# Ten dense steps of a graph kernel moved from its first part to its last, beside the gathers there

## The chip, the cores and the metric

One Trainium2 chip, one NeuronCore. The metric is the device time of one execution in microseconds (us), as the median of several runs. TensorE is PE in the profile, VectorE DVE, ScalarE ACT, GpSimd POOL and SyncE SP.

## The reference

Two graph layers run over 100,000 node rows of 128 floats and 25,000 edges sorted by destination. Both are residual, and each normalises and clips its input first. Cut to what matters (h is a row of the node table x):

```python
h = relu(layernorm(x))
# layer 0: attention over edges, 8 heads, then a gate, a norm and a feed-forward
att = softmax over the edges of one dst of ((h[src]Wk).(h[dst]Wq)/4 + w*W_dis)
he = segment_sum(att * (edge_attr_128 Wv), dst)
beta = sigmoid([he, h, he - h] W_beta)
y = beta*h + (1-beta)*he
x = x + layernorm(relu((layernorm(y)*g + b) W_ff1) W_ff2 + y)
# layer 1: continuous-filter convolution
h = relu(layernorm(x));  hh = h w_in + b_in
Wij = (ssp(edge_attr_32 w_f1 + b_f1) w_f2 + b_f2) * edge_weight
agg = segment_sum(hh[dst] * Wij, src)
x = x + ssp(agg w_o1 + b_o1) w_o2 + b_o2
```

A node with no edge as destination has he = 0, and one with no edge as source has agg = 0. For most nodes, then, the result is a plain dense function of the node's own row.

## The kernel before

The kernel has three parts.

**The first part** is one software-pipelined walk. It has 98 dense steps (names that begin with d_) and 49 edge steps (f_). A dense step takes 1,024 node rows as a 128 x 1024 tile through everything that a node without edges needs, and SP stores them to `out`. The edge step, one for every two dense steps, takes 512 edges: POOL gathers their source and destination rows (L488, eight gathers of 128 rows), the other engines make the attention logits, a running maximum, a running sum of exponentials and a running weighted sum (three scans on DVE), and SP spills the results. In the same part ACT's queue clears the table `agg` with 51 writes of 512 KB (L857).

`walk` gives every engine its own list of pieces (kind, lag, step). At tick n an engine does, in the order of its list, each step at index n - lag; EACH is one for each tick, SPARSE one for two ticks. Engines meet only at semaphores. The edge pieces have lags 2 to 12, the dense ones 0 to 5.

The dense step on each engine: DVE has three sets of four bn_stats (L733, L748, L806), a maximum (L741), a reduction (L755), two additions from PSUM (L795) and 13 small operations on 128 x 8; POOL has three operations on 128 x 1024 (`d_products` L595, `d_base` L602, `d_sum` L611); ACT has 16 activations of 128 x 128 (L926, L962), two pairs from PSUM (L942) and two copies (L934); PE transposes (L1027), multiplies up (L1039) and down (L1052) for two halves.

The edge step on PE, DVE and ACT uses three PSUM banks twice: the transposes and the products (`f_transposes`, `f_products`) write the same banks as `f_spreads`. So `f_transposes` waits for `f_q_done` of two groups before, which `f_sums` signals on DVE at L725. PE's order is spreads(g), transposes(g+2), products(g+2), logits(g+2), spreads(g+1).

**The second part** (b_) walks the 49 groups of 512 edges backwards, puts the corrected rows of nodes that are destinations over those in `out` (L492), and adds the messages into `agg` (L1227 on `agg`). An engine leaves this part at `edges_over`; POOL alone also waits for its own transfers.

**The third part** (c_) has for each group four gathers from `agg` on POOL (L488), the two products with PE, ACT and DVE (L1720, L1617, L1725, L1619 to L1625, L1467, L1731, L1477), and four scatter-adds of 128 rows into `out` (L1227). Since two tiles of a group may touch one row, they go in pairs: a pair waits until both scatter-adds of the pair before have landed. POOL's order is a pair, two gathers of the group three ahead, a pair, two gathers:

```python
walk(pool, EG, [(SOLO, 3, c_store(0)), (SOLO, 3, c_store(1)), (OCTO, 0, c_gather(0)), (OCTO, 0, c_gather(1)),
                (SOLO, 3, c_store(2)), (SOLO, 3, c_store(3)), (OCTO, 0, c_gather(2)), (OCTO, 0, c_gather(3))],
```

Of the kernel before, what the change touches and what calls it, by code (L numbers as in the profile page):

```python
# [20 lines left out]
class Groups:  # L21


    def __init__(self, every, slots):
        self.every, self.slots = every, slots
# [38 lines left out]
def walk(eng, ticks, pieces, parts=(1,), a_round=U, depth=5):  # L64
# [5 lines left out]
    first = -(-reach // a_round)  # L70
    rounds = (ticks - 1) // a_round

    def peeled(n):
        for kind, lag, step in pieces:
            if 0 <= n - lag < ticks and (n - lag) % kind.every == 0:
                step(At(0, (n - lag) // kind.every, 0, kind.slots, lambda c: c, lambda c, parts: 16 * parts * c))

    if rounds <= first:
        for n in range(ticks + last):
            peeled(n)  # L80
# [19 lines left out]
    for n in range(rounds * a_round, ticks + last):  # L100
        peeled(n)


EACH = Groups(1, U)
SPARSE = Groups(2, U)
SOLO = Groups(1, 1)
OCTO = Groups(1, 8)
ROUND = 8

# [17 lines left out]
def build(nc, x, x_pairs, attrT, fT, w_col, w_row, src_col, dst_col, idx_table, src_row, dst_table,  # L127
# [9 lines left out]
    assert GROUPS == SPARSE.every * EG  # L137
# [17 lines left out]
    lead_dram = nc.dram_tensor("lead_dram", [EG * P, T], I32, kind="Internal").ap()  # L155

    ctx = ExitStack()
    with ctx:
# [132 lines left out]
        zeros = sb("zeros", [P, ZERO_PIECE])  # L291
        consts_loaded, made, sp_passed, pool_passed, pe_passed, made_too, c_dve, c_act, c_pe, zeroed, agg_zero, c_centred = sems(
# [29 lines left out]
        ROOM = 46 * 1024  # L322
# [142 lines left out]
        def nodes_stored(eng):  # L465

            eng.wait_ge(agg_zero, 16 * -(-TABLE // ZERO_PIECE))
            all_of(eng, f_q_out, EG)
            all_of(eng, f_xd_out, EG)
            all_of(eng, d_stored, GROUPS)  # L470
# [6 lines left out]
        def node_rows(dram, at):  # L477
            at = min(at, N - RD) if isinstance(at, int) else at
            return dram[bass.ds(at, RD), :].rearrange("(p j) d -> p j d", j=TD)
# [16 lines left out]
        wb_b_pairs = wb_row[:].rearrange("p (a d b) -> p a d b", a=1, b=1).to_broadcast([P, PAIRS, D, 2])  # L496

        with nc.Block() as block:
            @block.sync
            def _(sp):  # L500
# [33 lines left out]
                def d_load(a):  # L534
                    k, at = a.slot(U), a.row(sp, P)
                    held(sp, sp_passed, d_v_done, a.done(U))
                    held(sp, sp_passed, d_xc_done, a.done(U))
                    sp.dma_start(d_x[:, k], col_of(x_pairs, at)).then_inc(d_loaded[k], 16)

                def d_store(a):  # L540
                    k, at = a.slot(U), a.row(sp, RD)
                    held(sp, sp_passed, d_out_done, a.done())
                    if isinstance(at, int) and at > N - RD:
# [1249 lines left out]
```

## Time and profile before

| | us |
|---|---|
| median of 3 runs | 3183.18 (3182.23 to 3183.44) |
| the profiled execution, its device time | 3187.79 |
| its span, first to last instruction | 3186.1 |
| busy in the span: PE, DVE, ACT, POOL | 2311.3, 2330.0, 2271.8, 2286.1 |
| first part, to the last dense or edge work | 0 to 1678.6 |
| second part, to the last scatter-add's landing | 1682.3 to 2526.2 |
| third part | 2526.5 to 3186.1 |

Each engine is busy some 72% of the span, but the parts differ: in the first three engines are near full, in the third only POOL is. Shares over the whole span say little here; the stages have to be read one by one.

### The profile page before, as it was taken

Reading aid. Unit: us, or ns where it says so; the run is one execution under the profiler, and the core shown is the slowest. Engines: PE = TensorE matmul, PEld = TensorE weight load, DVE = VectorE, ACT = ScalarE, POOL = GpSimd, SP = SyncE. Lnnn points to the kernel's source line nnn. Section 1 sums busy time; section 2 is a strip of 40 time slices with the busy share of each in tenths; the row PEclk is TensorE's granted clock in tenths of the full one; section 3 lists DMA queues with packets and bytes.
Section 4 is the critical chain, followed back from the end, with each engine's and each line's share of the span. In section 5 each row is a group of like instructions: output and inputs, shape, how many; then the busy total and the mean of one; then the engine's idle time right before and its main releaser. Section 6 shows DMA issues by size and latency. Waiting matters only on the chain. (4 is left out here: it accounts for less than half of the span.)

```text
span 3186.1 us, 46739 instructions
## 1 busy us (share of the span) xinstructions
PE 2311.3 (73%) x9810; PEld 1500.4 (47%) x9810; DVE 2330.0 (73%) x6398; ACT 2271.8 (71%) x5933; POOL 2286.1 (72%) x1538
## 2 busy tenths in 40 slices
PE   3898888888888888888875888888888443333332
PEld 2555555555555555455543666666666322222221
DVE  6899999999999999999977999899997111111111
ACT  3898988988988889888966888888887222222221
POOL 4777776767777677776732788778787688888886
PEclk9998989888998989989876787777777555555555
DMA  6643333333333323333314455555543233333332
GB/s 231 237 156 115 104 115 101 104 109 97 114 101 110 108 92 113 103 115 101 104 64 126 93 96 96 95 95 95 94 85 47 20 31 30 31 30 31 30 30 26
DMA packets 230361, 292.65 MB, mean 92 GB/s; under 512 B 112663, under 2 KB 139502, under 8 KB 230120
## 3 DMA queue, kind: packets, MB, share of 16 engines
q1 hardware_dynamic: 140784, 200.68, 20.7%
q0 software_dynamic: 81536, 62.77, 15.1%
q10 hardware_dynamic: 7800, 26.96, 2.1%
q14 instruction: 209, 1.71, 0.2%
q8 instruction: 32, 0.52, 0.1%
HBM read 155.25 MB, written 136.74 MB: 92 GB/s over the span
## 5 line engine op out<-in xcount | busy, mean ns | idle before, releaser
L1052 PEld LDWEIGHTS bank<-w_c,room 128*128 128x128 f32 x3136 | 454.2, 230 | 173.2 <-issue 117.9
L488 POOL DMA_INDIRECT room<-in_x_dram,room x392 | 451.0, 1151 | 104.9 <-issue 95.7
L1052 PE MATMUL bank<-w_c,room 128*128 128x128 f32 x3136 | 489.8, 321 | 48.6 <-DVE room L795 25.3
L611 POOL TENSOR_TENSOR room<-room 128x1024 f32<-128x1024 f32 x98 | 231.7, 2365 | 254.3 <-ACT room L962 252.5
L1039 PE MATMUL bank<-room,w_c 128*128 128x512 f32 x784 | 393.0, 625 | 0.0
L962 ACT ACTIVATE room<-room 128x128 f32<-128x128 f32 x784 | 328.6, 491 | 82.5 <-DVE room L823 82.4
L1227 POOL DMA_INDIRECT agg<-room x196 | 319.8, 1632 | 86.3 <-issue 58.9
L1227 POOL DMA_INDIRECT out_dram<-room x196 | 317.1, 1618 | 73.8 <-issue 57.4
L595 POOL TENSOR_TENSOR room<-room,wb_row 128x1024 f32<-128x1024 f32 x98 | 228.8, 2335 | 150.9 <-DVE room L741 149.9
L926 ACT ACTIVATE room<-room 128x128 f32<-128x128 f32 x784 | 319.3, 495 | 2.6 <-issue 2.6
L1617 ACT ACTIVATE room<-bank 64x512 f32<-64x512 f32 x49 | 29.0, 591 | 393.2 <-PE bank L1720 393.2
L492 POOL DMA_INDIRECT out_dram<-room x196 | 231.6, 1181 | 105.3 <-issue 59.6
L1467 DVE SCALAR_TENSOR_TENSOR room<-room,ssp_b 128x512 f32<-128x512 f32 x49 | 36.9, 752 | 309.7 <-ACT room L1625 309.7
L488 POOL DMA_INDIRECT room<-agg,room x196 | 205.2, 1047 | 62.3 <-issue 55.9
L942 ACT ACTIVATE room<-bank 128x512 f32<-128x512 f32 x392 | 209.0, 584 | 37.7 <-PE bank L1039 23.5
L602 POOL TENSOR_TENSOR room<-room,c_row 128x1024 f32<-128x1024 f32 x98 | 235.4, 2402 | 0.0
L1731 PE MATMUL bank<-w_o_sb,room 128*128 128x128 f32 x392 | 101.6, 441 | 168.2 <-DVE room L1467 168.2
L1027 PE MATMUL bank<-ident,room 128*128 128x128 f32 x784 | 137.5, 302 | 107.3 <-ACT room L926 61.6
L1731 PEld LDWEIGHTS bank<-w_o_sb,room 128*128 128x128 f32 x392 | 87.2, 327 | 244.5 <-DVE room L1467 193.8
L1663 PEld LDWEIGHTS bank<-w_c,room 128*128 128x128 f32 x784 | 162.5, 316 | 74.9 <-issue 70.0
L1039 PEld LDWEIGHTS bank<-room,w_c 128*128 128x128 f32 x784 | 147.2, 210 | 106.0 <-issue 106.0
L1720 PE MATMUL bank<-ident,room 128*64 128x128 f32 x196 | 50.9, 415 | 200.9 <-DMA room<-agg,room 200.9
(207 smaller groups left out, 6118.3 us busy)
## 6 DMA issues: line engine op xcount, KB each, us to landing
room<-in_x_pairs_dram SPq DMA_DIRECT2D x98, 512.0 KB, 4.2
out_dram<-room SPq DMA_DIRECT2D x98, 512.0 KB, 3.0
agg<-zeros ACTq DMA_DIRECT2D x50, 512.0 KB
xd_dram<-room SPq DMA_DIRECT2D x49, 264.0 KB, 2.2
room<-xd_dram SPq DMA_DIRECT2D x49, 264.0 KB, 4.4
room<-in_attrT_dram SPq DMA_DIRECT2D x49, 256.0 KB
q_dram<-room SPq DMA_DIRECT2D x49, 256.0 KB, 4.3
room<-q_dram SPq DMA_DIRECT2D x49, 256.0 KB, 3.2
```

What stands on the lines that cost most here:

```text
L488: pool.indirect_dma_start(to, None, dram, bass.IndirectOffsetOnAxis(ap=index, axis=0), bounds_check=last_row, oob_is_err=False).then_inc(s ...
L492: pool.indirect_dma_start(dram, bass.IndirectOffsetOnAxis(ap=index, axis=0), rows, None, bounds_check=last_row, oob_is_err=False).then_inc ...
L595: pool.tensor_tensor(by_pair(d_prod), by_pair(d_v[:, a.slot(U)]), wb_b_pairs, ALU.mult).then_inc(d_prod_done, 1)
L602: pool.tensor_tensor(d_xc[:, k].rearrange("p (q t d) -> p q t d", q=PAIRS, t=2), by_node(d_x[:, k]), c_b_pairs, ALU.add)\
L611: pool.tensor_tensor(d_out[:, k], d_out[:, k], d_xc[:, k].rearrange("p (j d) -> p j d", j=TD), ALU.add)\
L926: last = act.activation(d_un[:, j], node(d_v[:, a.slot(U)], j), ACT.Identity, bias=d_shift_u[:, s, j:j + 1], scale=d_rinv[:, s, j:j + 1])
L942: last = act.activation(d_rz[:, e * H2 + h], bank[:, D_Z + h], ACT.Relu)
L962: last = act.activation(d_out[:, k, j], node(d_y[:, s], j), ACT.Identity, bias=d_shift_y[:, s, j:j + 1], scale=d_ry[:, s, j:j + 1])
L1039: last = pe.matmul(bank[:, D_Z + h], w1_c[:, h * P:(h + 1) * P], d_unT[:, e], start=True, stop=True)
L1052: last = pe.matmul(tiles(D_O)[:, j], d_rz[:, e * H2 + h, j * P:(j + 1) * P], w2_c[:, h], start=(h == 0), stop=(h == H2 - 1))
L1227: pool.indirect_dma_start(dram, bass.IndirectOffsetOnAxis(ap=index, axis=0), rows, None, bounds_check=last_row, oob_is_err=strict, compute ...
L1731: last = pe.matmul(tiles(C_O)[:, j], c_ssp[:, j * P:(j + 1) * P], w_o2_sb[:], start=True, stop=True)
```

## The change

The last 10 dense steps leave the first part, which then has 88 (EARLY). In their place ACT's queue writes a huge value (3e38) over those 9,888 rows of `out`, one write of 512 KB in each of the first ten ticks. The ten steps run between the second part and the scatter-adds of the third. There POOL's three operations of a dense step are DVE's, and a fourth is added: SP loads the rows as they stand in `out`, DVE adds 3e38 to the shift of rows that were put already, and a minimum keeps those. POOL meanwhile issues 116 of the 196 gathers (29 groups, AHEAD), waits until the ten late steps are stored, and then runs the scatter-adds with one gather behind each pair instead of two; the last 9 groups have none. `agg`'s rows now have a place for all 49 groups in SBUF. The pieces of the third part are written out without a loop. SP's small loads of indices for each group become two loads for all.

```diff
-                walk(pool, GROUPS, [(SPARSE, 3, f_gathers((4, 5, 6, 7))), (EACH, 0, d_products), (EACH, 2, d_base),
+                walk(pool, EARLY, [(SPARSE, 3, f_gathers((4, 5, 6, 7))), (EACH, 0, d_products), (EACH, 2, d_base),
...
                 def zero_piece(a):
 
+                    if a.m < LATE and isinstance(a.rounds, int):
+                        skip, rows = late_rows(a.m)
+                        act.dma_start(rows, unwritten[skip:P, :].rearrange("p (j d) -> p j d", j=TD)).then_inc(agg_zero, 16)
...
+                edges_over(sp)
+                sp.dma_start(c_idx[:], idx_table[:, 0:EG * T].rearrange("p (g t) -> p g t", t=T)).then_inc(c_ready, 16)
+                sp.dma_start(c_lead[:], lead_dram.rearrange("p (g t) -> p g t", t=T)).then_inc(c_ready, 16)
...
+                unrolled(LATE, [(EACH, 0, d_load), (EACH, 4, d_load_old), (EACH, 6, d_store)])
...
-                all_of(pool, b_put, EG, T)
                 for landed in b_added:
                     pool.wait_ge(landed, 16 * EG)
...
+                unrolled(-(-AHEAD // 2), [(EACH, 0, c_gathers)])
+                all_of(pool, b_put, EG, T)
+                all_of(pool, d_stored, LATE)
...
+                        if AHEAD * T + 2 * a.m + j < EG * T:
+                            c_gather(AHEAD * T + 2 * a.m + j)
...
+                unrolled(EG, [(SOLO, 0, c_store(0)), (SOLO, 0, c_store(1)), (SOLO, 0, c_gather_later(0)), (SOLO, 0, c_store(2)),
+                              (SOLO, 0, c_store(3)), (SOLO, 0, c_gather_later(1))])
...
+                    dve.tensor_tensor(d_out[:, k], d_out[:, k], d_old[:, a.slot(2)], ALU.min).then_inc(d_out_done, 1)
+
+                unrolled(LATE, [(EACH, 0, d_stats), (EACH, 4, d_stats_of_y), (EACH, 4, d_spread_of_y), (EACH, 0, d_clipped),
+                                (EACH, 0, d_products), (EACH, 0, d_stats_of_v), (EACH, 3, d_sums(0)), (EACH, 0, d_dots),
+                                (EACH, 4, d_shift_of_y), (EACH, 1, d_gates), (EACH, 2, d_base), (EACH, 5, d_sum),
+                                (EACH, 5, d_unless_put), (EACH, 1, d_shift), (EACH, 3, d_sums(1))])
```

The late steps' waits between engines are those of the early ones.

## Rows read from the trace of the kernel before

**Rows 1.** The page's PE clock in 40 slices, in tenths.

```profile
PEclk9998989888998989989876787777777555555555
```

**Rows 2.** Windows: us; busy of PE, PEld, DVE, ACT, POOL; clock, DMA share, GB/s.

```profile
400.00:800.00 400.00, 346.23 (x1458) 212.75 (x1457) 370.74 (x1002) 355.92 (x936) 284.48 (x171) 0.90 0.34 105
1660.00:1680.00 20.00, 9.66 (x11) 2.86 (x10) 9.14 (x12) 2.41 (x3) 0.00 (x0) 0.50 0.07 30
2700.00:3000.00 300.00, 117.71 (x317) 63.64 (x318) 46.63 (x136) 71.22 (x115) 244.26 (x183) 0.50 0.31 30
```

**Rows 3.** One line, 700 to 1600 us: count; min/median/max ns; first to last start.

```profile
L755 DVE TENSOR_REDUCE room<-room x55: 1199/1211/1220, 705.5 to 1594.3; 128x8 f32<-128x1024 f32 x55
```

**Rows 4.** Timeline, end of the first part: start, length, what, [idle before].

```profile
1638.14 1.12 PE L1015 MATMUL bank<-room,head_to 8*128 8x512 f32 x2
...
1647.96 0.69 DVE L725 TENSOR_TENSOR room<-room,bank 128x512 f32<-128x512 f32 x1
...
1648.80 1.94 PE L992 MATMUL bank<-ident,room 128*128 128x128 f32 x8 [7.82 <-DVE room L725]
...
1655.98 0.69 DVE L676 TENSOR_TENSOR room<-room,bank 128x512 f32<-128x512 f32 x1 [5.86 <-ACT room L883]
...
1662.27 1.91 PE L1017 MATMUL bank<-room,head_to 8*128 8x512 f32 x2
...
1666.26 0.69 DVE L725 TENSOR_TENSOR room<-room,bank 128x512 f32<-128x512 f32 x1
```

**Rows 5.** Timeline of the first part: an ACT wait beside the writes of its queue.

```profile
126.50 1.09 ACT L942 ACTIVATE room<-bank 128x512 f32<-128x512 f32 x2 [1.11 <-issue]
```

**Rows 6.** Timeline: end of the second part, a gather, first c_ matmul, first scatter-add.

```profile
2503.98 0.39 ACT L1606 ACTIVATE room<-bank 128x256 f32<-128x256 f32 x1 [5.97 <-PE bank L1707]
...
2531.87 0.99 POOL L488 DMA_INDIRECT room<-agg,room  x1 [0.30 <-issue]
...
2533.14 1.03 PE L1720 MATMUL bank<-ident,room 128*64 128x128 f32 x4 [29.28 <-DMA room<-agg,room]
...
2544.51 1.62 POOL L1227 DMA_INDIRECT out_dram<-room  x1 [2.54 <-DVE room L1477]
```

**Rows 7.** The page's DMA issues: count, KB each, median us to landing.

```profile
room<-in_x_pairs_dram SPq DMA_DIRECT2D x98, 512.0 KB, 4.2
```

**Rows 8.** Timeline and groups by line and shape, DVE in the first part.

```profile
28.97 1.40 DVE L733 BATCH_NORM_STATS2 room<-room 128x6 f32<-128x256 f32 x4
...
L795 DVE TENSOR_TENSOR room<-room,bank 128x512 f32<-128x512 f32 x96 | 65.3, 680 | 0.0
L741 DVE TENSOR_TENSOR room<-room 128x1024 f32<-128x1024 f32 x49 | 59.8, 1220 | 0.0
L772 DVE TENSOR_TENSOR room<-room 128x8 f32<-128x8 f32 x48 | 8.1, 168 | 1.7
```

**Rows 9.** Timeline: the same 16 matmuls of a dense half at two clocks.

```profile
1447.76 2.05 PE L1052 MATMUL bank<-w_c,room 128*128 128x128 f32 x16
...
1454.70 3.78 PE L1052 MATMUL bank<-w_c,room 128*128 128x128 f32 x16
```

**Rows 10.** Gathers of the first part: by line (mean ns), and min/median/max ns.

```profile
L488 POOL DMA_INDIRECT room<-in_x_dram,room x196 | 226.8, 1157 | 52.4 <-issue 47.4 <-ACT room L962 4.3
L488 POOL DMA_INDIRECT room<-in_x_dram,room x392: 992/999/1902, 44.8 to 1621.4; - x196
```

**Rows 11.** Timeline, third part: first scatter-adds of successive pairs, two gathers between.

```profile
2564.05 1.62 POOL L1227 DMA_INDIRECT out_dram<-room  x1 [0.30 <-issue]
...
2570.57 1.62 POOL L1227 DMA_INDIRECT out_dram<-room  x1 [0.30 <-issue]
```

**Rows 12.** Timeline, end: pairs with no gather between.

```profile
3172.76 1.54 POOL L1227 DMA_INDIRECT out_dram<-room  x1 [2.59 <-DMA out_dram<-room]
3174.60 1.54 POOL L1227 DMA_INDIRECT out_dram<-room  x1 [0.31 <-issue]
...
3178.78 1.54 POOL L1227 DMA_INDIRECT out_dram<-room  x1 [2.65 <-DMA out_dram<-room]
```

More of the change, by code:

```diff
@@ L70, in walk @@
     first = -(-reach // a_round)
+    most = max(kind.count or ticks for kind, _, _ in pieces)
     rounds = (ticks - 1) // a_round
@@ L74, in peeled @@
         for kind, lag, step in pieces:
-            if 0 <= n - lag < ticks and (n - lag) % kind.every == 0:
+            if 0 <= n - lag < (kind.count or ticks) and (n - lag) % kind.every == 0:
                 step(At(0, (n - lag) // kind.every, 0, kind.slots, lambda c: c, lambda c, parts: 16 * parts * c))
     if rounds <= first:
-        for n in range(ticks + last):
+        for n in range(most + last):
             peeled(n)
@@ L99, in walk, with unrolled @@
                             lambda c, n, table=sixteens: table[c, n]))
-    for n in range(rounds * a_round, ticks + last):
+    for n in range(rounds * a_round, most + last):
         peeled(n)
+def unrolled(ticks, pieces):
+    for n in range(ticks + max(lag for _, lag, _ in pieces)):
+        for kind, lag, step in pieces:
+            if 0 <= n - lag < ticks:
+                step(At(0, n - lag, 0, kind.slots, lambda c: c, lambda c, parts: 16 * parts * c))
 EACH = Groups(1, U)
-SPARSE = Groups(2, U)
+SPARSE = Groups(2, U, 98)
 SOLO = Groups(1, 1)
@@ L496, in build, with dense_on_sync, d_load, d_store @@
         wb_b_pairs = wb_row[:].rearrange("p (a d b) -> p a d b", a=1, b=1).to_broadcast([P, PAIRS, D, 2])
+        def dense_on_sync(sp, late=False):
+            def d_load(a):
+                k, at = a.slot(U), (EARLY + a.m) * P if late else a.row(sp, P)
+                held(sp, sp_passed, d_v_done, a.done(U))
+                held(sp, sp_passed, d_xc_done, a.done(U))
+                sp.dma_start(d_x[:, k], col_of(x_pairs, at)).then_inc(d_loaded[k], 16)
+            def d_store(a):
+                k = a.slot(U)
+                if late:
+                    skip, rows = late_rows(a.m)
+                    sp.wait_ge(d_out_done, a.done())
+                    sp.dma_start(rows, d_out[skip:P, k]).then_inc(d_stored[k], 16)
+                    return
+                at = a.row(sp, RD)
+                held(sp, sp_passed, d_out_done, a.done())
+                sp.dma_start(out[bass.ds(at, RD), :].rearrange("(p j) d -> p j d", j=TD), d_out[:, k]).then_inc(d_stored[k], 16)
+            return d_load, d_store
@@ L1152, in rstd_of_rows, with batch_of @@
             return xs[:, T * D + 3 * T:T * D + 4 * T]
[L1154 to L1157 removed]
+        def batch_of(group):
+            return 0 if group < AHEAD else 1 + (group - AHEAD) // BATCH
+        edges_end = taken[0]
+        taken[0] = after_edges
+        c_idx = fsb("c_idx", [P, EG, T], I32)
+        c_lead = fsb("c_lead", [P, EG, T], I32)
```

556 lines of the change are left out of this document (308 added, 248 removed).

## The prediction

> **What bounds the kernel now.** I read the slices of the page first: the clock row falls in two steps, from nine tenths to seven and to five [rows 1], so there are three parts with three limits. The windows say which engine each leans on. In the first part DVE is busy 370.7 of 400 us, ACT 355.9, PE 346.2; in the third POOL 244.3 of 300 and nothing else over 118 [rows 2]. Then the stretches one by one.
>
> First part: DVE's reduction comes once in a dense step; 55 of them from 705.5 to 1594.3 [rows 3] make (1594.3 - 705.5) / 54 = 16.46 us a tick, 32.9 us for two dense steps and one edge step. DVE sets it.
>
> Third part: a pair of scatter-adds with two gathers behind it comes every 2570.57 - 2564.05 = 6.52 us [rows 11], POOL never waiting, only issuing. The first is at 2544.51 [rows 6], the last pair at 3178.78 [rows 12], 97 pairs later: 634.3 us, 6.54 each. Pairs at the very end, with no gather between, come every 3178.78 - 3172.76 = 6.02 us, and POOL waits 2.6 us for the landing of the pair before [rows 12]. So the gathers are not worth their 1.0 + 0.3 us each here [rows 6]: taking both out of a pair gives 0.52 us, since a wait stands behind them.
>
> **Term 1, the dense steps leave the first part.** Ten ticks now hold edge work only, five groups. What was 5 x 32.9 us becomes five periods of the edge chain alone, and that is no sum of engine times: `f_transposes` must wait for `f_sums` of two groups before, over the shared PSUM banks. The end of the first part shows the loop nearly bare [rows 4]: DVE's L725 ends at 1648.65, PE's transposes start at 1648.80 after 7.8 us of idleness, L676 follows at 1655.98, the spreads end at 1664.18, the next L725 ends at 1666.95. One turn is 18.3 us. Bounds: a 512-column pair of matmuls took 1.12 us at 1638.14 and 1.91 at 1662.27 (with a clock of 0.50 in 1660 to 1680 [rows 2]). With all of the turn at the upper of TensorE's two levels (2.4 GHz, a granted clock of 1) I work out 14.2 (three spreads 2.7 less, transposes 0.9 less, and 0.5 of waits on an ACT still busy with dense work), with all at the lower (1.2 GHz) 21 (products and logits some 3.5 more, less that ACT wait). I take the turn seen, 18.3: gain 5 x (32.9 - 18.3) = **-73 us**, bounds -93 and -59. POOL's 30 operations and SP's 20 transfers go with the steps; neither was the limit. The drain behind the last dense tick is as before.
>
> **Term 2, the fill of `out`.** Ten more 512 KB writes in ACT's queue, ahead of its work in ticks 0 to 9. Beside four such writes ACT idled 1.11 us [rows 5]; a fifth costs at most that per tick, 11 in all, and nothing where DVE is late anyway: **+2**, bounds 0 and 11. The extra memset and the larger table of indices lie beside the first loads: 0; were that cover gone, 1 us.
>
> **Term 3, when the scatter-adds can begin.** Before: 2544.51. After, two things must be over.
>
> The gathers: POOL's last add of the second part still sets 2526.5 as their start. 116 at 0.99 + 0.30 us [rows 6] are 151, end 2678. In the first part, beside a busy DVE, the same instruction has a mean of 1.157 [rows 10]; the late steps keep DVE as busy, so I take 116 x 1.457 = 169, end 2695.5.
>
> The late steps: SP may issue the loads as soon as ACT's L1606 of 2503.98 is done [rows 6], with 4.2 us to landing [rows 7]: start 2509.5. DVE's work of a late step: three bn_stats sets at 1.40, maximum 1.22, reduction 1.21 [rows 3, 8], two additions of which each delays the next by 0.62, thirteen small ones at 0.17 with their waits 3.2 [rows 8]: 11.1. The four operations on 128 x 1024 that DVE takes on were 2.4 us on POOL; on DVE the like one is 1.22 [rows 8]: 4.9. Two small ones more: 0.4. Sum 16.4. PE's loop of a step (four blocks of matmuls, two sets of transposes, two pairs of activations, the halves sharing banks) is some 12.6 us at the upper clock and 18.2 at the lower, from 2.05 and 3.78 us for one block [rows 9]; between the clocks DVE mostly sets the time. I take 17.0 a step, bounds 16.0 and 18.2 plus 2 for waits that the two orders add. Ten: 170; behind the last step's DVE work its chain runs alone, +7; then the first group of the third part, whose ACT work stands behind the last dense activations: from transposes to result before it was 2544.5 - 2533.1 = 11.4 us [rows 6], of which some 3.5 lie beside the last sum and minimum: +7.8. In all 2509.5 + 184.8 = 2694.
>
> Both come out together, near 2696: **+151.5 us**. Bounds: 2680 (gathers at 1.29, PE quick), +135.5; and 2717 (20 a step), +172. The new wait of POOL for the late stores has all 196 scatter-adds and 80 gathers queued behind it; DVE, ACT and PE can run four groups into the third part and then stand.
>
> **Term 4, the scatter-adds.** 80 pairs with one gather behind them, 17 with none. One gather (1.3 us) fits into the 2.6 of idleness, so both kinds should take the landing-bound 6.02 to 6.1. 97 x 6.06 = 588 against 634.3: **-46**, bounds -50 (all at 6.02) and -8 (80 pairs stay at 6.5). The c_ chain of a group took some 10 to 11.4 us, below two pairs' 12.1.
>
> **Sum.** -73 + 2 + 151.5 - 46 = **+34.5**, on the profiled execution 3186.1 to 3220.6 of span. Its device time 3187.8 is 4.6 above the median; on the median 3183.2 + 34.5 makes **3217 us**. The reason in one line: a dense step gives 7 us where it leaves and costs 17 where it goes, and the gathers that lie beside it were worth 0.5 us a pair where they stood.
>
> **A rule that speaks of this.** The row first: gathers of the first part go from 0.99 to 1.90 us at the longest, one in four above 1.4, beside DVE operations with two inputs in SBUF [rows 10]. The Trainium skill (GPSIMD Engine Reference, Specifications) says that GpSimd shares its SBUF interfaces with VectorE and contends with DVE instructions in a two-port mode or with two SBUF inputs. By it the moved operations, all with two SBUF inputs, work against the gathers that they run beside, and the sum would be by 1.457 a gather as taken; without it 2694 instead of 2695.5.
>
> **Rivals.**
> (a) The clock stays up (faster). If TensorE were granted the upper level in the edge tail and in the late steps, term 1 is -93 and term 3 the gathers' +135.5, with -49 for the pairs: -7, **3176**. For: in the first part the clock is 0.90 with PE as busy as it would be in the late steps at the lower level. Against: the tail row is at 0.50 with PE idle half the time [rows 2]. It decides where the turns are down at 14.3 us and the first scatter-add into `out` starts before 2600 in the trace after.
> (b) The gathers become the bound: at the longest row, 1.90 + 0.30, 116 take 255 us and the first scatter-add comes 86 us later than forecast: **3303**. For: DVE has nine long two-input operations a step. Against: the median is 0.999.
> (c) One gather is not hidden: pairs stay at 6.5, +37: **3254**. Against: 2.6 us of idleness at the end.
> (d) Nothing measurable: the tail at 14.5 us a turn (-92), late steps at 16.0 and gathers at 1.29 (+140), with +2 and -46 some **3187**. For: each is a bound above. Against: all three have to fall together.
> (e) The late steps at 20 to 21 us, the two in-order lists adding waits: **3238 to 3245**.
>
> **How the numbers follow.** Forecast 0.56, (e) 0.12, (c) 0.06, (b) 0.06, (a) 0.10, (d) 0.10. Range 3184 to 3252: it takes in the bounds of terms 1 and 3 upward, (e), most of (d), and leaves (a), (b) and most of (c) out. A difference of 0.2% (6.4 us) is what a measurement can tell from none. Faster by more: 0.10, from (a). Within: 0.10, from (d). Slower: 0.80.
>
> **What would show it.** In the profile after: five turns of L725 some 18 us apart with L755 absent between, the first part ending near 1608; L755 again ten times, 17 us apart, from some 2440; the first scatter-add into `out` near 2625 (2696 less 71); pairs every 6.05 us; POOL's idleness before L1227 put down to the DMA. Wrong if the turns are under 15 or the late steps under 15.5, if the first scatter-add comes before 2600, or if pairs keep 6.5.

## The result and the profile after

The changed kernel takes 3221.51 us (median of 4, 3215.69 to 3224.73) against 3182.89 in the same comparison: ratio 1.0119, 95% interval 1.0106 to 1.0132. Between the medians that is 38.6 us. The profiled execution took 3223.0 us with a span of 3221.3, 35.2 us above the span of before, which was profiled in an execution some 5 us above its median. The stages below are read from profiled executions.

The page's TensorE clock in 40 slices, the span's busy totals, and windows (us; busy of PE, PEld, DVE, ACT, POOL; clock, DMA share, GB/s) of the edge tail, the late steps (with the end of the second part, then alone) and the third part:

```profile
PE 2304.5 (72%) x9810; PEld 1500.5 (47%) x9810; DVE 2367.3 (73%) x6458; ACT 2277.1 (71%) x5933; POOL 2219.1 (69%) x1509
...
PEclk9998899999899988897667777777767855555555
...
1500.00:1600.00 100.00, 68.07 (x130) 25.65 (x129) 57.81 (x120) 40.77 (x82) 31.23 (x30) 0.67 0.18 59
2430.00:2550.00 120.00, 70.44 (x335) 49.76 (x336) 111.86 (x277) 77.78 (x215) 87.17 (x76) 0.80 0.37 109
2460.00:2595.00 135.00, 90.00 (x464) 64.07 (x462) 119.43 (x289) 101.91 (x271) 106.20 (x95) 0.90 0.39 116
2700.00:3000.00 300.00, 127.18 (x375) 74.72 (x373) 48.76 (x156) 83.57 (x135) 210.79 (x152) 0.54 0.27 28
```

The clock row shows a new bump of seven to eight tenths at the slices where the late steps lie; before, those slices stood at seven and then five [rows 1]. DVE is the full engine there, 111.86 of 120 us; POOL is busy with gathers for 87.17. From 2460 on the granted clock is 0.90: the late steps ran mostly at the upper of the two levels.

The dense reduction over two stretches (one line; count, min/median/max ns, first to last start), steps 44 to 88 of the first part, then its first 44:

```profile
L592 DVE TENSOR_REDUCE room<-room x45: 1194/1211/1219, 714.2 to 1435.8; 128x8 f32<-128x1024 f32 x45
...
L592 DVE TENSOR_REDUCE room<-room x44: 1201/1211/1224, 26.9 to 714.2; 128x8 f32<-128x1024 f32 x44
```

The 44th stands at 714.2, against 705.5 before [rows 3]: the first part is 8.7 us late already while its work is the same. It is still 8.9 us late at the 80th. At the 88th it is 5.7 (1430.1 before), but that is not the lateness shrinking. Steps 80 to 82, before and after:

```profile
L755 DVE TENSOR_REDUCE room<-room x3: 1201/1212/1215, 1298.0 to 1332.8; 128x8 f32<-128x1024 f32 x3
...
L592 DVE TENSOR_REDUCE room<-room x3: 1201/1211/1215, 1306.9 to 1339.3; 128x8 f32<-128x1024 f32 x3
```

Two steps take 34.8 us before and 32.4 after. Before, such a long pair comes once in eight steps (again from 1430.1 to 1464.8). By the code of `walk` that is where a new round of its loop begins; with 88 steps the loop ends at step 80, with 98 at step 96. So the 80th step is the last that can be compared one to one, and what is won behind it belongs to the steps that left.

Where the dense steps are gone, the turn of the edge chain:

```profile
1557.00 0.69 DVE L982 TENSOR_TENSOR room<-room,bank 128x512 f32<-128x512 f32 x1
...
1557.84 1.94 PE L1089 MATMUL bank<-ident,room 128*128 128x128 f32 x8 [2.91 <-DVE room L982]
...
1568.27 1.12 PE L1112 MATMUL bank<-room,head_to 8*128 8x512 f32 x2
1569.23 1.02 PE L1113 MATMUL bank<-room,head_to 8*128 8x512 f32 x2
1570.09 1.28 PE L1114 MATMUL bank<-room,head_to 8*128 8x512 f32 x2
1574.34 1.94 PE L1089 MATMUL bank<-ident,room 128*128 128x128 f32 x8 [2.97 <-DVE room L982]
```

L982 is L725 of before. The loop is the one of [rows 4], transposes behind the sums and sums behind the spreads. A turn is 1574.34 - 1557.84 = 16.5 us, and in this one the spreads took 3.1 us, where those of the turn in [rows 4] took 5.5. L982 starts at 1505.47, 1524.13, 1540.57, 1557.00, 1573.51 and 1589.95: one turn of 18.7 us, whose spreads took 5.5 us, and four of 16.4 to 16.5, with spreads of 3.7, 3.4, 3.1 and 4.5 us. So the spreads are not the turn alone: these four agree although their spreads do not.

The end of the late steps and the start of the third part, on all engines:

```profile
2594.01 1.22 DVE L1583 TENSOR_TENSOR room<-room 128x1024 f32<-128x1024 f32 x1
...
2616.38 1.00 POOL L504 DMA_INDIRECT room<-agg,room  x1 [0.31 <-issue]
2618.84 0.18 DVE L1595 RECIPROCAL room<-room 128x4 f32<-128x4 f32 x1 [23.61 <-DMA room<-agg,room]
...
2618.86 1.06 PE L1863 MATMUL bank<-ident,room 128*64 128x128 f32 x4 [33.24 <-DMA room<-agg,room]
...
2628.20 1.13 DVE L1608 TENSOR_SCALAR room<-bank,room 128x128 f32<-128x128 f32 x4 [2.17 <-PE bank L1874]
...
2630.24 1.61 POOL L1334 DMA_INDIRECT out_dram<-room  x1 [12.86 <-DVE room L1608]
```

The last minimum ends at 2595.2, the last of 116 gathers starts at 2616.38, and only then, when all have landed, does any work on the gathered rows begin: DVE has been idle for 23.61 us and TensorE for 33.24. `batch_of` gives groups 0 to 28 one number, so one semaphore, and `c_up` and `c_hidden` of group 0 wait on it for the gathers of all 29. The first scatter-add is 12.86 us behind the end of the last gather: a landing of 1.5 us and the whole chain of 11.4 us.

Pairs in the third part, with one gather in the gap:

```profile
2636.31 1.58 POOL L1334 DMA_INDIRECT out_dram<-room  x1 [1.20 <-DMA out_dram<-room]
2638.19 1.54 POOL L1334 DMA_INDIRECT out_dram<-room  x1 [0.30 <-issue]
2640.04 1.07 POOL L504 DMA_INDIRECT room<-agg,room  x1 [0.30 <-issue]
2642.29 1.58 POOL L1334 DMA_INDIRECT out_dram<-room  x1 [1.18 <-DMA out_dram<-room]
```

2642.29 - 2636.31 = 5.98 us, where [rows 11] had 6.52, and POOL now waits 1.2 us for a landing in each.

So the 35.2 us are made up like this, each from four instants that both profiles show (end of the first part, first c_ gather, first scatter-add into `out`, end of the span):

```
                                        before    after    difference
end of the first part                  1678.56  1602.25    -76.3
to the first c_ gather                   847.98   848.49     +0.5
first c_ gather to first scatter-add      17.97   179.50   +161.5
first scatter-add to the end             641.6    591.1     -50.5
span                                    3186.1   3221.3    +35.2
```

### The profile page after: what moved, and what is told of

It reads as the page before. It is cut to its first block and busy times, and to the rows that moved or that the text cites. A ratio compares the mean times of both kernels' runs of the same rounds, so it can differ in the third digit from the quotient of the medians.

```text
span 3221.3 us, 45246 instructions
## 1 busy us (share of the span) xinstructions
PE 2304.5 (72%) x9810; PEld 1500.5 (47%) x9810; DVE 2367.3 (73%) x6458; ACT 2277.1 (71%) x5933; POOL 2219.1 (69%) x1509
## 5 line engine op out<-in xcount | busy, mean ns | idle before, releaser
L780 PEld LDWEIGHTS bank<-w_c,room 128*128 128x128 f32 x3136 | 446.0, 226 | 211.3 <-issue 110.1
L780 PE MATMUL bank<-w_c,room 128*128 128x128 f32 x3136 | 481.7, 317 | 87.1 <-DVE room L632 43.6
L1334 POOL DMA_INDIRECT out_dram<-room x196 | 306.0, 1561 | 180.1 <-DMA out_dram<-room 129.9
L557 POOL TENSOR_TENSOR room<-room 128x1024 f32<-128x1024 f32 x88 | 208.1, 2365 | 222.3 <-ACT room L738 221.2
L1608 DVE TENSOR_SCALAR room<-bank,room 128x128 f32<-128x128 f32 x196 | 55.2, 344 | 347.9 <-DMA out_dram<-room 313.2
L508 POOL DMA_INDIRECT out_dram<-room x196 | 233.5, 1191 | 107.4 <-issue 55.0
L541 POOL TENSOR_TENSOR room<-room,wb_row 128x1024 f32<-128x1024 f32 x88 | 206.0, 2341 | 134.9 <-DVE room L578 134.0
L504 POOL DMA_INDIRECT room<-agg,room x196 | 215.6, 1100 | 65.2 <-issue 65.2
L548 POOL TENSOR_TENSOR room<-room,c_row 128x1024 f32<-128x1024 f32 x88 | 211.4, 2402 | 0.0
L1801 PEld LDWEIGHTS bank<-w_c,room 128*128 128x128 f32 x784 | 163.4, 318 | 74.8 <-issue 69.8
L755 PEld LDWEIGHTS bank<-ident,room 128*128 128x128 f32 x784 | 96.1, 153 | 215.4 <-ACT room L710 108.5
```

The source lines that it names most:

```text
L504: pool.indirect_dma_start(to, None, dram, bass.IndirectOffsetOnAxis(ap=index, axis=0), bounds_check=last_row, oob_is_err=False).then_inc(s ...
L508: pool.indirect_dma_start(dram, bass.IndirectOffsetOnAxis(ap=index, axis=0), rows, None, bounds_check=last_row, oob_is_err=False).then_inc ...
L548: pool.tensor_tensor(d_xc[:, k].rearrange("p (q t d) -> p q t d", q=PAIRS, t=2), by_node(d_x[:, k]), c_b_pairs, ALU.add)\
L557: pool.tensor_tensor(d_out[:, k], d_out[:, k], d_xc[:, k].rearrange("p (j d) -> p j d", j=TD), ALU.add)\
L755: last = pe.transpose(bank[:, D_TR, j * P:(j + 1) * P], d_un[:, e * T + j], ident[:])
L780: last = pe.matmul(tiles(D_O)[:, j], d_rz[:, e * H2 + h, j * P:(j + 1) * P], w2_c[:, h], start=(h == 0), stop=(h == H2 - 1))
```

## The experiments

Each kernel was run on some chip beside the kernel before, whose median lay between 3185.7 and 3190.7 us in these comparisons (3182.9 above), so times are compared by ratio. A reading of a stage is of one execution, and much the same code does not always take the same time: from the end of the first part to the first c_ gather it was 844.8 to 852.1 us in the twelve profiles. "Pair" is a pair of scatter-adds of the third part.

**One: is it the shared semaphore?**

```diff
-            return 0 if group < AHEAD else 1 + (group - AHEAD) // BATCH
+            return sum(group >= b for b in (4, AHEAD, AHEAD + BATCH, AHEAD + 2 * BATCH))
```

> Edit: the gathers of the first four groups count on a semaphore of their own, those of groups 4 to 28 on another; nothing else is changed. Theory (batch): in the changed kernel nothing of the third part begins before the last of the 116 gathers has landed, because all 29 groups share one semaphore; TensorE starts at 2618.9 and the first scatter-add at 2630.2, though the late steps end near 2596. With the split the first group's chain (11.4 us) runs between the last late step (2595) and the last gather (2617), and the first scatter-add comes right behind the last gather's issue, at 2618 to 2619: 11 to 12 us earlier, pairs unchanged at 5.99, so the time is 11 to 12 us below the changed kernel (ratio to the kernel before 1.0075 to 1.0085). Rival (late steps): the late steps and their last store are the bound, as my prediction had it jointly; then the first scatter-add stays near 2630 and the time is unchanged (1.012). Second rival: the chain run beside the gathers slows them (a gather beside two-input VectorE operations takes up to 1.9 us and not 1.0), which gives back up to 5 us: 6 to 8 us below the changed kernel.

Measured: 3212.0 us, ratio 1.0074 (1.0058 to 1.0091), span 3211.9. TensorE's c_ transposes by line, and POOL where the gathers end:

```profile
L1863 PE MATMUL bank<-ident,room x196: 272/421/422, 2585.4 to 3145.4; 128*64 128x128 f32 x196
```

```profile
2615.76 1.00 POOL L504 DMA_INDIRECT room<-agg,room  x1 [0.30 <-issue]
2617.06 1.61 POOL L1334 DMA_INDIRECT out_dram<-room  x1 [0.30 <-issue]
```

The third part's work now begins at 2585.4, among the late steps' last, its first result starts at 2600.7, and the first scatter-add is issued 0.30 us behind the last gather: 164.8 us behind the first gather and not 179.5. Of these 14.7 us the span shows 9.4; the first gather came 1.5 us later in this execution, behind a second part 1.7 us longer, and the pairs took 6.03 us and not 5.99 (97 of them: 3.8 us). Not all of the 14.7 is the semaphore either: the gathers took 164.5 us and not 166.6, because POOL in the changed kernel stands 3.28 us before the 114th gather, which the profile puts down to no wait (the same stop is in three other kernels below, and not in this one). 12.6 us are the landing and the chain. The batch theory holds. The late steps are not the bound in the changed kernel: the gathers are, with the landing and the chain behind them.

**Two: how far below the gathers do the late steps end?** With 25 groups ahead and the batches of seven left as they are, which was tried first and expected some 22 us below the changed kernel, the kernel never ends and has no time: group 39 waits for its batch of groups 39 to 45, whose last gather POOL issues behind pairs of group 41. So the batches were cut anew. Two kernels with fewer groups ahead, the first four groups on their own semaphore in both. Where more than one gather a gap is needed, the first `TWO` gaps take two. The batches must be small enough that the last gather of a batch is issued before the batch's first scatter-add; their first groups are in `FIRST`. From the sixth batch on they count on top of semaphores that the second part has used and is done with.

```diff
-AHEAD = 29
+AHEAD = 26        # second kernel: 16
+TWO = 0           # 40
+FIRST = (4, 26, 35, 43, 47)       # (4, 16, 31, 41, 46, 48)
...
+            return sum(group >= b for b in FIRST)
...
+                        start = AHEAD * T + gap + min(gap, TWO)
+                        for i in range(start, min(start + (2 if gap < TWO else 1), EG * T)):
+                            c_gather(i)
```

> Edit: as e1 (first four groups on a semaphore of their own), and 26 groups' gathers ahead, not 29; the other 92 gathers go one in each gap of the third part, in batches small enough for that. Theory (gathers ahead bound down to where the late steps end): 12 gathers of 1.42 us less, so the first scatter-add falls from 2617.1 by 17 us to 2600, where the late steps and the first group's chain end too (first result in e1 at 2600.7, last minimum stored by about 2598); a gather in a gap costs nothing, since a wait for a landing fills it. Time 14 to 17 us below e1: 3195 to 3198, ratio to the kernel before 1.003 to 1.004. Rival (a gather put into the gaps costs its 0.5 us in the pairs that had none, 12 of them): 3201 to 3204. Rival (late steps bound already): no gain on e1.

> Edit: as e5, but only 16 groups' gathers (64) ahead; 132 are left, two in each of the first 40 gaps and one in the next 52. Theory (late steps bound here, 14.75 us each): the 64 gathers are issued by about 2545, and the first scatter-add still waits for the late steps' stores and the first group's chain, at 2600 to 2603, no earlier than in e5; the 40 gaps with two gathers cost 0.5 us each (6.52 against 5.99), +20 us. Time about 20 us above e5, 3215 to 3220, ratio 1.010 to 1.011. Rival (the gathers alone set the start): the first scatter-add falls by 40 x 1.42 = 57 us to 2545 and the time to 3160. Rival (late steps run quicker once POOL has stopped issuing gathers beside them, since POOL and VectorE hold each other up): first scatter-add some 5 to 10 us earlier than in e5.

Measured: with 26 groups 3204.31 us, ratio 1.0053 (1.0036 to 1.007); with 16 groups 3225.31 us, ratio 1.0113 (1.0093 to 1.0134). POOL in the second:

```profile
2547.58 1.00 POOL L505 DMA_INDIRECT room<-agg,room  x1 [0.30 <-issue]
2609.02 1.62 POOL L1340 DMA_INDIRECT out_dram<-room  x1 [60.44 <-DVE room L1616]
```

The 64 gathers are over at 2548.6 and POOL stands for 60.44 us behind the late steps and the first chain. From first gather to first scatter-add it is 152.9 us, and 150.7 with 26 groups, where POOL waits 1.53 us for the chain. So some 151 to 153 us is what ten late steps and the first chain need, and 104 gathers fill it; the 12 beyond that cost 14 us. With 26 groups the first scatter-add came near where it was expected, the time did not, 0.2% below the first experiment's and not 0.5: the pairs took 6.09 us on the mean and not 6.03, 6 us over 97. Twelve more pairs have a gather, which by the table further down is worth half a microsecond in all. The median pair with a gather is 6.03 us in both kernels; the mean is up because 13 pairs took over 6.25 us, one of them 7.01, where the first experiment has three such pairs. Why there are more of them these runs don't tell.

From the first dense reduction to the last minimum the kernel with 26 groups has 2439.2 to 2595.2, 156.0 us, with gathers beside nearly all of it, and that with 16 groups 2444.3 to 2600.2, 155.9 us, with POOL silent for the last 50. The third rival of the second kernel, that the late steps gain 5 to 10 us where POOL is silent, falls. A smaller price could hide: these 50 us are mostly the end of the last steps, in which DVE is not full, and from the last reduction to the last minimum it was 46.0 us there against 47.0 with gathers beside it (46.2 in the changed kernel).

**Three: are the late steps really free behind the gathers, and what does a step earn in the first part?** `LATE = 4`, the rest as in the changed kernel.

> Edit: 4 late steps and not 10, with the fill of 4 pieces; gathers and pairs as in the changed kernel. Theory: the first part takes three more turns with a dense step in them (two dense steps a turn of 32.9 us against 16.4 without), so +49.5 us for three turns, less up to 3.5 us for six fill pieces not written; the late steps lie wholly behind the gathers, so that the first gather to the first scatter-add changes only by the gathers that no longer run beside dense work (1.30 us and not 1.43 for some 60 of them: -8 us). Sum +36 to +46 us on the changed kernel, 3257 to 3268, ratio to the kernel before 1.023 to 1.027. Rival (late steps bound): six late steps of 14.75 us less, -88 us, would come off the path there and the time would fall by 40 us, to 3180.

Measured: 3263.43 us, ratio 1.0242 (1.0223 to 1.0261), span 3260.3, 39.0 above the changed kernel's. The minimum's line, and TensorE's first c_ transposes:

```profile
L1583 DVE TENSOR_TENSOR room<-room x4: 1224/1224/1266, 2530.2 to 2550.7; 128x1024 f32<-128x1024 f32 x4
```

```profile
2653.75 1.06 PE L1863 MATMUL bank<-ident,room 128*64 128x128 f32 x4 [111.43 <-DMA room<-agg,room]
```

Four late steps are over at 2551.9, and TensorE waits 111.43 us for gathers. The first part ends 45.3 us later than in the changed kernel (1647.5 against 1602.25), and the first gather comes 42.8 us later (2493.5 against 2450.7), as the second part was 2.5 us shorter in this execution. Three turns of 32.9 - 16.4 = 16.5 us are 49.5; the 4.2 that are missing are near what six pieces of fill cost (next experiment). From first gather to first scatter-add it is 171.6 us, 7.9 less, because the gathers behind the last late step go at 1.30 us each. The rival by which six steps are saved on the path falls.

**Four: what the fill costs, and where.** One kernel writes each piece a second time, to a scratch table; one writes the ten pieces in the last four dense steps' ticks.

```diff
+                        act.dma_start(twice_dram[a.m * RD:(a.m + 1) * RD, :].rearrange("(p j) d -> p j d", j=TD),
+                                      unwritten[:].rearrange("p (j d) -> p j d", j=TD)).then_inc(agg_zero, 16)
```

```diff
-                    if a.m < LATE and isinstance(a.rounds, int):
-                        skip, rows = late_rows(a.m)
+                    for m in range(a.m - EARLY + 4, LATE, 4) if isinstance(a.rounds, int) and a.m >= EARLY - 4 else ():
+                        skip, rows = late_rows(m)
```

> Edit: each of the ten 512 KB pieces of the huge fill is written twice, the second time to a scratch table that nothing reads. Theory (the fill costs transfers): in the changed kernel reduction 44 stands 8.7 us and reduction 88 5.7 us later than before; a doubled fill adds the same again, so the time is 5 to 10 us above the changed kernel (ratio to the kernel before 1.0135 to 1.015), and the dense reductions are later by 8 us at step 25 already. Rival (the lateness comes from elsewhere, or the queue makes up for it by the end of the part): no change, 1.012. If all 5.12 MB stood on the path at some 410 GB/s it would be 12.5 us.

> Edit to the changed kernel: the ten pieces of the huge fill are written in the last four dense ticks of the first part and no longer in its first ten; all else as in the changed kernel. Theory (the fill costs where the transfer engines are already full): in the first 170 us they move 400 GB/s and more with a busy share of 0.75 to 0.65, later in the part 105 to 110 with 0.33. There the fill is free, and dense reduction 44 returns to some 706 to 708 (714.2 in the changed kernel, 705.5 before), reduction 88 to some 1430; time 5 to 6 us below the changed kernel, ratio to the kernel before 1.010. Rival (the pieces cost the same 5 to 13 us wherever they stand, since ACT issues them or the edge chain's own small transfers queue behind them in the tail): reduction 44 early, but the first c_ gather at 2450 as in the changed kernel, and no change in time. Second rival (the lateness of 8.7 us at step 44 has nothing to do with the fill): reduction 44 stays at 714.

Measured: twice, 3240.76 us, ratio 1.0164 (1.0147 to 1.0181); at the end, 3214.25 us, ratio 1.0095 (1.0076 to 1.0114). The dense reduction of the kernel with two fills, all 88 steps; then that of the kernel with the fill at the end, its first 44, with its first 150 us:

```profile
L593 DVE TENSOR_REDUCE room<-room x88: 1195/1211/1232, 27.0 to 1448.6; 128x8 f32<-128x1024 f32 x88
```

```profile
L592 DVE TENSOR_REDUCE room<-room x44: 1196/1213/1225, 27.0 to 705.5; 128x8 f32<-128x1024 f32 x44
...
20.00:170.00 150.00, 100.06 (x455) 62.93 (x456) 123.56 (x356) 109.88 (x302) 96.89 (x61) 0.94 0.64 237
```

Of the changed kernel the same 150 us:

```profile
20.00:170.00 150.00, 94.04 (x420) 61.47 (x420) 116.10 (x338) 101.34 (x278) 89.96 (x57) 0.93 0.70 264
```

A second fill puts the 88th step 12.8 us later still (1448.6 against 1435.8). Its ten pieces of 512 KB are 5.2 MB, which makes 410 GB/s, the rate of the changed kernel's transfers from 25 to 30 us (410 GB/s) and from 30 to 35 (415), when all 16 DMA engines are busy. So it stands on the path whole, more than I expected, although over the 150 us the engines are busy only 70% of the time. With the fill at the end the 44th step is at 705.5, to the tenth where it was before [rows 3], the first stretch moves 237 GB/s and does 123.56 us of DVE work and not 116.10 (the 400 GB/s and more that I had put down for the first 170 us hold for single stretches of 5 us, not for the whole), and the 80th is at 1297.9, where it was before (1298.0). The 88th is 9.2 us ahead of the changed kernel's, the end of the first part 11.0, the first c_ gather 11.8 (2438.9). Both rivals fall: at the part's end, where the DMA engines have room, the fill shows no cost. By the profiles the expected 5 to 6 us were too few; by the ratios the gain is some 8 us, with intervals that don't exclude 6.

The 44th reduction gives the price by the piece, over all kernels: 705.5 to 705.9 with no piece ahead of it, 707.4 with two, 709.0 and 709.8 with four, 713.5 to 714.5 with ten, 726.9 with twenty. That is 0.9 us a piece up to ten and 1.3 beyond.

**Five: how many steps pay?** The prices so far can be put together: fewer late steps, only as many gathers ahead as they hide, two gathers in as many of the first gaps as that leaves.

```diff
-LATE = 10                          # and -AHEAD = 29
+LATE = 4;  AHEAD = 12;  TWO = 56;  FIRST = (4, 12, 23, 34, 42, 46, 48)
+LATE = 2;  AHEAD = 8;   TWO = 72;  FIRST = (4, 8, 15, 22, 29, 36, 43, 47)   # the other kernel
```

> Edit: 4 late steps, 12 groups' gathers (48) ahead, two in each of the first 56 gaps and one in the next 36; first four groups on a semaphore of their own. Theory (additive prices): first part 36.6 us longer up to the first gather than in e1 (2493.5 in e3 against 2452.3 in e1, which holds six fill pieces fewer), the first scatter-add some 65 us behind the first gather (four late steps end at 2552 in e3, 59 us behind it; 48 gathers take 66), so at 2559; pairs 97 x 6.0 and 28 us for 56 second gathers, end near 3178. Time 3178 to 3184, ratio 0.998 to 1.000: level with the kernel before or up to 0.2% faster. If so the moved steps win only as far as they fit into POOL's own time, and ten are too many. Rival (the second gather in a gap costs 1.3 us, not 0.5): 45 us more, 3225. Rival (the first part's end does not come with LATE as counted): first gather more than 5 us from 2493.

> Edit: 2 late steps, 8 groups' gathers (32) ahead, two in each of the first 72 gaps and one in the next 20; first four groups on a semaphore of their own. Theory (additive prices): the first gather 16.4 less 1.2 us later than with four late steps, near 2508 to 2509; two late steps of 8.4 us less bring the start forward to some 45 us behind it, 2554; pairs 97 x 6.0 plus 36 us for 72 second gathers: end near 3181. Time 3178 to 3186, ratio 0.998 to 1.001, within 3 us of e7. Rival (fewer late steps are always better, since each costs more late than it gives early): 5 us or more below e7. Rival (more late steps are better up to four): 5 us or more above e7.

> Edit: e7 (4 late steps, 48 gathers ahead, two in each of the first 56 gaps) with its four fill pieces in the last four dense ticks. Theory: four pieces in the full stretch cost 0.6 us each by the changed kernel (5.7 for ten), 1.3 by the doubled fill: 2 to 5 us below e7 in ratio, 1.0005 to 1.0015 to the kernel before. Rival (additive prices hold exactly, and e7's remaining excess is the fill): below 1.000. Rival (no effect): 1.002.

Measured: four late steps 3192.77 us, ratio 1.0021 (1.0011 to 1.003); two 3188.0 us, 1.0014 (1.0004 to 1.0024); four with the fill at the end 3183.24 us, 0.9993 (0.9984 to 1.0003). The first was expected at 0.998 to 1.000, the second at 0.998 to 1.001. The 4.8 us between these two don't decide which is better, as their intervals overlap. Between the first and the third the ratio falls by 0.28%, some 9 us, with intervals that stay apart, and the 94th dense reduction stands at 1533.0 and 1526.8. It stood at 1530.7 in the third experiment, whose first part is the same as the first's, so the profiles give four pieces 3.9 to 6.2 us, and 2 to 5 were expected. The profiled execution of the first was 8 us above its median, and its first gather came at 2504.5, over 5 us from the 2493 that I had named, against 2493.5 in the third experiment. So the fill is part of what the first kernel took over the forecast, and the rest is not shown.

With two gathers in a gap and one and none side by side in one kernel, the three kinds of pair can be told apart (means over the starts of each pair's first scatter-add, by the number of gathers behind the pair; n in brackets):

```
                              none        one        two
before                      6.10 (5)      -        6.56 (92)
changed                     5.95 (17)   6.00 (80)    -
4 groups' own semaphore     6.00 (17)   6.04 (80)    -
16 groups ahead             6.04 (5)    6.07 (52)  6.61 (40)
4 late steps, fill at end   5.96 (5)    6.02 (36)  6.57 (56)
26 groups ahead             6.01 (5)    6.09 (92)    -
2 late steps                6.09 (5)    6.07 (20)  6.56 (72)
```

The first gather in a gap costs 0.1 us at most, 0.03 to 0.08 in most of these kernels, and the second 0.49 to 0.56. Of the 116 gathers ahead only those that would be second in a gap are worth 0.5 us there; ahead, one costs 1.35 to 1.45.

**Six: a version that gains.** With four late steps and the fill at the end, the first late step waited 9.57 us for a load that SP issues behind the second part. Their first two inputs go into the two buffers that held the zeros and the huge value. In the same kernel 10 groups go ahead and not 12 (`AHEAD = 10`, `TWO = 64`, with batches to match), so what it gains is of both edits together.

```diff
-        d_x = fsb("d_x", [P, U, PAIRS * D * 2])
+        d_x = Slots(zeros, unwritten, fsb("d_x", [P, U, PAIRS * D * 2]))
...
+                for m in range(2):
+                    d_load(At(0, m, 0, U, lambda c: c, lambda c, parts: 16 * parts * c))
                 edges_over(sp)
```

> Edit: e10 with the inputs of the first two late steps loaded ahead, into the two buffers that held the zeros and the huge value (free by then), so that the late steps no longer wait 9.57 us for a load behind the second part; and with 10 groups (40 gathers) ahead and not 12, two in each of the first 64 gaps. Theory (the late steps' end is the bound, and it moves with their start): VectorE's first late instruction starts when ACT's last of the second part is over, 5 us earlier than in e10, the late steps end 5 us earlier relative to the first gather, the first scatter-add comes at 57 to 58 us behind the first gather (66.5 in e10), and 8 more second gathers cost 8 x 0.55 = 4.4: time 4 to 5 us below e10, ratio 0.997 to 0.999. Rival (the four steps are bound by the gathers ahead alone): 40 x 1.37 = 55 us behind the first gather, ratio 0.997. Rival (the loads ahead collide with the second part's last loads and delay the first gather): ratio 1.000 or above.

Measured: 3180.96 us against 3190.73 for the kernel before on the same chip, ratio 0.9968 (0.9955 to 0.998). DVE's first late work, and POOL's first scatter-add:

```profile
2466.92 1.41 DVE L581 BATCH_NORM_STATS2 room<-zeros 128x6 f32<-128x256 f32 x4 [4.27 <-ACT room L1760]
```

```profile
2545.59 1.00 POOL L515 DMA_INDIRECT room<-agg,room  x1 [0.30 <-issue]
2552.02 1.62 POOL L1355 DMA_INDIRECT out_dram<-room  x1 [5.43 <-DVE room L1631]
```

The wait before the first late work is 4.27 us, on ACT's last of the second part, and that work starts 24.1 us ahead of the first gather (19.2 without the early load). The first scatter-add comes 61.0 us behind the first gather (66.5 with 48 gathers ahead and no early load; 57 to 58 expected), and the late steps bound it: POOL waits 5.43 us. This kernel is faster than the kernel before by 0.3%, with an interval that keeps clear of 1.

## Why the prediction was right in its sum, and where its steps were not

It said +34.5 us of span from -73, +2, +151.5 and -46; between the profiled executions it was +35.2, from -85.2, +8.9, +161.5 and -50.5 (and +0.5 in between), and between the medians +38.6. The first two are split at the 80th dense reduction, as below. Every term was off, by 4.5 to 12 us, two up and two down. That the sum came within a microsecond of the spans is in good part luck.

**Term 1**, -73, was -85.2: the stretch from the 80th dense reduction to the end of the part went from 380.6 us (1298.0 to 1678.6) to 295.3 (1306.9 to 1602.2). The changed kernel's tail has five turns more than the one before, and four of them were 16.4 to 16.5 us and not the 18.3 read from [rows 4], inside the bounds of 14.2 and 21. I took the one turn that the trace of before shows, the last but one of a tail running empty, in which the spreads took 5.5 us; the one turn of the changed kernel with such spreads took 18.7. The clock was 0.67 over 1500 to 1600, between the two levels, and 0.50 in the last 17 us, as it was in the last 20 before [rows 2]. That the turns are shorter because more of their matmuls ran at the upper level is my reading; no run holds the clock fixed. Two of the longer pairs of steps at the start of a loop round went as well, at 2.4 us each; the 32.9 us a turn, a mean over rounds, held some 3 us of these. The turns just ahead of the added ones were 2.2 us shorter in all.

**Term 2**, +2, was +8.9 at the 80th reduction, within 0 and 11; by the kernel with the fill at the end it is 9.2 at the 88th and 11.0 at the end of the part. Its step failed: "nothing where DVE is late anyway" counted ACT's wait [rows 5] and not the transfers. The profile counts the transfers of both queues against the same 16 DMA engines. Their busy share in 20 to 170 us was 0.64 with the fill elsewhere, 0.70 with it there, and 0.72 with two. The Trainium skill (DMA: Bandwidth & Descriptors, Rules for kernel authors) says that spreading DMAs over issuing engines gains no bandwidth, as all of them run on the same 16. By it a fill in ACT's queue is paid by the other transfers wherever the engines are full; the doubled fill's 12.8 us and the 705.5 with the fill at the end agree. Which transfer then held the steps up, the profiles don't show: the waits that DVE has more there are on ACT and PE.

**Term 3**, +151.5, was +161.5, still inside its bounds, and its working failed in two steps. "I take 17.0 a step": DVE's late steps in full flow took 14.7 to 15.1 us, under the 15.5 that I had named as a sign of error. One step of DVE, from reduction to reduction:

```profile
2503.25 1.21 DVE L592 TENSOR_REDUCE room<-room 128x8 f32<-128x1024 f32 x1
2504.50 0.23 DVE L595 SCALAR_TENSOR_TENSOR room<-room,wb_nsum 128x8 f32<-128x8 f32 x1
...
2506.36 1.22 DVE L548 TENSOR_TENSOR room<-room,c_row 128x1024 f32<-128x1024 f32 x1
2507.49 1.22 DVE L557 TENSOR_TENSOR room<-room 128x1024 f32<-128x1024 f32 x1
...
2517.93 1.21 DVE L592 TENSOR_REDUCE room<-room 128x8 f32<-128x1024 f32 x1
```

From 2504.50 to 2506.36 twelve small ones are done, 0.16 us each with no wait to speak of, and three more stand elsewhere: 2.2 us in all and not 3.2 + 0.4. DVE is never idle, so my 16.4 was 1.4 too high there, some 0.3 more in long operations that begin before the one ahead of them is over (2507.49 behind a start at 2506.36), and the 0.6 for waits between the lists did not come. So the late steps and the first chain needed 151 to 153 us from the first gather on, by the second experiment, where the prediction had 167.5 (2694 less 2526.5). The other step: "both come out together, near 2696". They did not. The late steps were over 21 us ahead of the last gather, and the first group's chain was counted behind them alone, as +7.8. It stood behind the gathers, landing and all, 12.9 us, because the semaphore of group 0 counts 116 of them. The diff shows `batch_of`; I read the number of gathers ahead from it and not the wait. The first kernel of the experiments takes that wait out and gets 14.7 us back up to the first scatter-add. The gathers themselves were sized well: 166.6 us from the first's start to the last's end, 169 predicted; 166.6 + 12.9 is the 179.5 of the table. That too is a little lucky: the last 15 ran with DVE quiet, at 1.30, and the stop of 3.28 us is in the 166.6. The first part's long gathers, over 1.4 us, are one in five (80 of 392) and not the one in four that I wrote; the sum used only their mean.

**Term 4**, -46, was -50.5: pairs at 5.99 us and not 6.06. The reasoning held: one gather in a gap costs next to nothing (6.00 against 5.95 us), and both kinds wait for the landing.

Of the rivals, (a) came in one of its halves and not in its time: the clock was 0.90 in the late steps from 2460 on, but 0.67 in the tail, with turns of 16.4 us and not 14.3, and the late steps were not what bound: the gathers kept the first scatter-add at 2630 and not before 2600. (b) named the right bound at the wrong price: the gathers set the start at 1.44 us each, not at 2.20, so its 86 us did not come. (c) falls by pairs of 5.98 us with a gather in them, (d) by gathers at 1.44 us where it needed 1.29, (e) by 14.7 to 15.1 us a late step where it needed 20.

On the rule that I had weighed, the rows first: the gathers took 1.44 us each beside ten late steps and 1.37 beside four, 1.30 with DVE quiet, and the late steps took 156.0 and 155.9 us with and without gathers beside their last 50. The Trainium skill (GPSIMD Engine Reference, Specifications) says that GpSimd's SBUF interfaces are shared with VectorE, with contention against instructions with two SBUF inputs. The trace agrees for the gathers; of a price on VectorE's side nothing was seen here, as far as that comparison reaches.

The one-line reason of the prediction, that a step gives 7 us where it leaves and costs 17 where it goes, should read: it gives (32.9 - 16.4) / 2 = 8.2 us, takes some 14.8 where it goes, and is free there only behind gathers that were themselves worth 0.5 us for the second of a gap and nothing for the first.

## What to carry to other kernels

Before work is moved beside a queue's own work, price that queue's work where it stood: the first gather in each gap cost 0.1 us at most there and 1.4 us ahead, so only as many should go ahead as the moved work hides. Read a moved wait's count as well as its place: one semaphore for a large batch makes its first user wait for the last landing. Put bulk writes where the DMA engines have room, not where an issuing queue has.

## What the runs showed of the hardware

- A pair of scatter-adds with no gather or one in its gap took 5.93 to 6.10 us on the mean in every kernel; a second gather adds 0.49 to 0.56 us.
- On top of a first stretch of 150 us at 264 GB/s, 5.2 MB more of writes from ACT's queue made the 88th dense step 12.8 us later; a like amount written at the part's end cost nothing that shows.
- Beside a busy DVE the gathers take 1.35 to 1.45 us each on the mean, against 1.30 beside a quiet one; ten late steps took 156.0 us with gathers beside nearly all of them and 155.9 with none in the last 50 us.
- What stays open: why more pairs were long with 26 groups ahead, what sets the four equal turns of 16.4 us, and what stops POOL for 3.28 us before its 114th gather.
